# The first attention's late query projections: two in each of rounds 0 and 1, or one in each of rounds 0 to 3

### What is the reference?

```python
for start in range(0, S, W):                   # S = 1024, W = 512
    wq = q[:, :, start:end, :]
    scores = jnp.einsum('bhqd,bhkd->bhqk', wq, k[:, :, :end, :]) * scale
    mask = jnp.triu(jnp.ones((ws, end), dtype=bool), k=1)
    scores = jnp.where(mask[None, None], neg, scores)
    attn = jax.nn.softmax(scores, axis=-1)
    outs.append(jnp.einsum('bhqk,bhkd->bhqd', attn, v[:, :, :end, :]))
x = _layernorm(x + out @ Wo.T)                 # then five more such sublayers
```

### What was edited?

The late projections 4 to 7 were issued two to a round in rounds 0 and 1, after the last two turns of the round before and ahead of the attends. They are now issued one to a round in rounds 0, 1, 2 and 3, at the same place within the round. Nothing else differs; the folded output weights of the flow attention are in both kernels. With `Q_SLOTS = 4`, `W = 2` and `C = 4`, the bound `W * C - Q_SLOTS` is 4.

```diff
         if 1 <= i <= len(GROUPS):
             steps += [("a_turn", i - 1, 2), ("a_turn", i - 1, 3)]
-        if i < W:
-            steps += [("a_query", W * C // 2 + 2 * i), ("a_query", W * C // 2 + 2 * i + 1)]
+        if i < W * C - Q_SLOTS:
+            steps.append(("a_query", Q_SLOTS + i))
         if i >= 2:
             steps += of_two_ago[(i - 2) % 5]
```

### What does the profiler show before the change?

How to read it: one execution, slowest core, us unless ns; L and a number is a source line. 1 busy time by engine, 2 the same in 40 slices (tenths; PEclk the granted TensorE clock), 3 DMA queues, 4 the chain that set the end, 5 groups by cost and what they waited for, 6 DMA issues and landing times.

```text
span 2663.0 us, 36977 instructions
## 1 busy us (share of the span) xinstructions
PE 2360.4 (89%) x12984; PEld 1307.9 (49%) x13000; DVE 1578.1 (59%) x3089; ACT 1243.6 (47%) x2858; POOL 702.1 (26%) x1001
## 2 busy tenths in 40 slices
PE   8889999988888999998888999988888899999776
PEld 3555544445465544444546554444454655444343
DVE  4664634468676561557867655065786746516588
ACT  5753311268574422127857441222885733122395
POOL 0002321037401232013820213101480021410266
PEclk9999999999999999999999999999999999999888
DMA  8001100010300200000030111001003010100000
GB/s 294 17 10 53 46 16 32 0 48 9 109 18 10 70 28 16 32 16 32 9 125 2 49 31 28 32 16 48 1 17 117 2 57 23 44 0 1 0 1 32
DMA packets 58987, 99.41 MB, mean 37 GB/s; under 512 B 13364, under 2 KB 13748, under 8 KB 58296
## 3 DMA queue, kind: packets, MB, share of 16 engines
q1 hardware_dynamic: 58808, 97.06, 10.9%
HBM read 88.66 MB, written 8.39 MB: 36 GB/s over the span
## 4 chain that ended last, share of the span: by engine, by line
PE 67%; DVE 21%; ACT 7%; issue 4%; POOL 1%; DMA 0%; DVEq 0%; POOLq 0%; ACTq 0%; SPq 0%
PE psum L378 22%; PE psum L372 18%; DVE neg_max L1064 6%; PE psum L472 3%; PE psum L456 3%; PE psum L764 2%; PE psum L522 2%; PE psum L736 2%; DVE turned L1114 2%; DVE f_a L1071 2%; ACT xT L806 1%; DVE f_top L1349 1%; PE psum L542 1%; DVE f_g L1339 1%; PE psum L593 1%
## 5 line engine op out<-in xcount | busy, mean ns | idle before, releaser
L372 PE MATMUL psum<-xT,weights 128*128 128x512 f32 x1152 | 508.8, 595 | 18.8 <-DMA weights<-in_a_k 10.3
L372 PEld LDWEIGHTS psum<-xT,weights 128*128 128x128 f32 x1152 | 214.9, 191 | 271.8 <-issue 253.4
L378 PE MATMUL psum<-weights,mixed 128*128 128x512 f32 x768 | 338.5, 596 | 0.0
L783 ACT ACTIVATE prob<-psum,neg_max 128x128 f32<-128x128 f32 (+3 forms) x512 | 264.9, 543 | 98.7 <-DVE neg_max L1064 98.7
L378 PE MATMUL psum<-weights,xT 128*128 128x512 f32 x640 | 288.8, 595 | 2.4 <-DVE recip L1252 1.6
L1387 POOL TENSOR_SCALAR var<-stats 128x1 f32<-128x1 f32 x192 | 61.2, 319 | 795.1 <-DVE stats L1015 795.1
L1064 DVE TENSOR_REDUCE neg_max<-psum 128x1 f32<-128x128 f32 (+3 forms) x512 | 211.1, 483 | 57.6 <-PE psum L461 29.4
L472 PE MATMUL psum<-ident,prob 128*128 128x128 f32 x1280 | 168.2, 274 | 83.1 <-DVE turned L1114 83.1
L1400 POOL TENSOR_TENSOR f_a<-f_a,f_z 128x256 f32<-128x256 f32 x256 | 199.3, 787 | 131.0 <-DVE f_a L1071 127.3
L378 PEld LDWEIGHTS psum<-weights,mixed 128*128 128x128 f32 x768 | 144.3, 191 | 179.6 <-issue 178.8
L806 ACT COPY xT<-psum 128x512 f32<-128x512 f32 x128 | 67.1, 595 | 333.8 <-PE psum L411 333.8
(11 more groups left out here) (243 smaller groups left out, 4069.4 us busy)
## 6 DMA issues: line engine op xcount, KB each, us to landing
xT<-in_xT SPq DMA_DIRECT2D x8, 1024.0 KB, 6.3
x<-in_x SPq DMA_DIRECT2D x8, 1024.0 KB, 7.8
out<-x SPq DMA_DIRECT2D x16, 512.0 KB, 2.8
weights<-in_a_k SPq DMA_DIRECT2D x4, 1024.0 KB, 5.5
weights<-in_a_q SPq DMA_DIRECT2D x4, 1024.0 KB, 5.0
weights<-in_a_v SPq DMA_DIRECT2D x4, 1024.0 KB, 5.0
w1f<-in_w SPq DMA_DIRECT2D x4, 1024.0 KB, 15.0
w2f<-in_w SPq DMA_DIRECT2D x4, 1024.0 KB, 17.3
```

The source lines that it names most:

```text
L372: last = mm(bank[:, 0:n], weights[weight][:, c, heads(g)], rhs(c), start=(c == 0), stop=(c == C - 1))
L378: last = mm(bank, lhsT(c), weights[weight][:, c, :], start=(c == 0), stop=(stop and c == C - 1))
L783: last = run(sb["prob"][:, slot, o:o + keys], bank[:, o:o + keys], ACT.Exp, bias=sb["neg_max"][:, n, qc, j:j + 1], accum_out=sb["a_sum"][: ...
```

### How fast was the old version?

| what | value |
|---|---|
| time, median of 3 | 2662.95 us |
| profiled execution: its time / its span | 2664.87 / 2663.0 us |
| PE busy | 2360.4 us (89%) |
| DVE busy | 1578.1 us (59%) |
| ACT busy | 1243.6 us (47%) |
| granted TensorE clock, mean | 0.975 |
| granted clock from 54 to 170 us and from 711 to 830 us | 1.00 |

### What happened to the run time?

The edit hardly moved the run time (-0.23%).

The changed kernel takes 2657.1 us, the median of 11 runs (2653.05 to 2662.91); the kernel before takes 2662.73 us in 11 runs (2660.51 to 2665.23). The ratio is 0.9977, 95% interval 0.9968 to 0.9987, so 5.6 us or 0.23% are gone, with an interval of 3.5 to 8.5 us. The profiled execution took 2657.28 us, its span is 2655.3 us at a mean granted clock of 0.976; before, the span was 2663.0 us at 0.975.

The account below looks back on a forecast made before the run. TensorE was taken to set the pace of these rounds, except for a short wait from the third on; 4.2 us added minus 5.2 gained gives -1.0 us per element, about -4.3 in four: 2658.6 us, range 2656.0 to 2661.2.

Parts of the forecast that it names:

- the return of the four score banks: Round 0's end: the next scores need all four banks back from ScalarE, so removing one projection gains 1.75 us, not 3.44.
- took this round for dense: Round 1 of each element's first attention: no TensorE wait, so removing one projection gains the whole 3.44 us.
- a wait that it fills: Rounds 2 and 3: the added projection fills about 1.35 us of TensorE idle after the attend; each round grows 2.1 us.
- The prediction's way to a slower kernel: Rounds 2 and 3: ScalarE's copy delays the turned copies, the wait returns; +1.7 us per element, 2669.8 us.
- The sum of -1.0 us per element: First attention of each element: 4.2 us added in rounds 2 and 3 minus 5.2 us gained in rounds 0 and 1.
- that nothing else would move: Outside the four rounds: same instruction count and granted clock already full in this stretch, so no other time should change.
- a difference under 0.2%: Whole kernel: time within 0.2% of the kernel before, chance 0.66; faster by over 0.2% 0.28, slower by over 0.2% 0.06.
- the predicted range: Whole kernel's time: between 2656.0 and 2661.2 us, with 8 chances in 10, around 2658.6 us.

### Why was the prediction right, and where one step failed?

**The main cause.** The late query projections now stand where TensorE would otherwise wait, and this takes 1.04 us off the 20 rounds of each batch element, 4.17 us in the four, of 5.6 us measured (2662.73 to 2657.1 us). Three things add up to it, each seen in the trace. In the first element round 0 went from 9.98 to 8.23 us, round 1 from 10.03 to 6.59, and rounds 2 and 3 grew from 5.87 and 5.88 to 7.96 and 7.97. The remaining 1.4 us, and a scatter of some 10 us between runs of one program, go with TensorE's granted clock outside these rounds, as far as the traces show (3.0 us of it in the profiled pair).

**Round 0 gives 1.75 us, not a whole projection.** The prediction held this round at its end by the return of the four score banks: predicted 1.75, measured 1.75. A projection costs 3.44 us, but ScalarE has to read the score banks to the end before the next scores may go in; its last read ends 0.14 us before they start. With only the move of one projection out of round 0 (late projections in rounds 0, 1, 1, 2) it took 8.22 us as well, and with no projection in it at all still 7.32 us, TensorE idling 3.72 us in it.

**Round 1 gives the whole 3.44 us.** The prediction took this round for dense, without a wait on TensorE, and the trace agrees (10.03 to 6.59). With only the move out of round 1 (late projections in rounds 0, 0, 1, 2) the same 3.44 us appeared, and the rounds took 1.35 us less per element, more than with the full change, since the move out of round 0 by itself costs 0.33 us.

**Rounds 2 and 3 grow by 2.1 us each.** A projection of 3.44 us against a wait that it fills: predicted 2.1, measured 2.09. It swallows the wait of 1.31 us that stood ahead of the transposes. The prediction's way to a slower kernel, that this wait returns behind ScalarE's added copy, did not come (idle time 0). The sum of -1.0 us per element was measured as -1.04. For four elements the prediction took off 4.3 us, where its own terms (1.75 + 3.44 - 2 x 2.09) make 4.0; measured were 4.17.

**What failed: that nothing else would move, since the granted clock is full in this stretch.** It is full in the attention, 1.00 before and after, but not in the stages behind it, and there it changed. In the profiled pair, 3.0 of 7.7 us come from there, with four dips to 1.2 GHz gone and two new: the window from 427 to 434 us was granted 0.79 before and 1.00 after, and the same instructions took 8.50 and 6.92 us. The change does not fix this. Run again, the same program has 0.80 in that window, and its nine runs lie at 2653.1 to 2653.6 us (mean clock 0.980), 2657.3 to 2658.3 (0.976 to 0.978) and 2662.3 to 2663.0 (0.974 and 0.975). So the chances were put too firmly on a difference under 0.2%; the size of the term for the rounds was right, and what lies beyond the rounds carried the measured time just past that bound, to 0.23%. That the total fell into the predicted range, 2656.0 to 2661.2 us, is in part luck: of the 20 runs of the changed kernel 11 lie in it, and the move out of round 1 alone, 5.4 us shorter in the rounds, measured the same time as the kernel before.

**How far the median can be trusted.** The kernels of this study; the median time is set against the kernel before that ran with each, rounds and span against the one profiled execution of the kernel before. The last column is an estimate: one straight line of time over mean granted clock, with the same slope for all, laid through the single runs of all rows and of the kernel before (it gives -1.6 us for each 0.001 of clock), and the distance of each kernel from the kernel before along it. The clock is known to 0.001 only, so a distance of 1 us is within its error.

| kernel | rounds, four elements | profiled span | median time | at equal mean clock (estimate) |
|---|---|---|---|---|
| changed | -4.2 us | -7.7 us | -5.6 us | -4.5 us |
| changed, again | -4.2 us | -7.0 us | -5.6 us | -3.3 us |
| only the move out of round 0 | +1.3 us | -9.6 us | +1.3 us | +2.7 us |
| only the move out of round 1 | -5.4 us | -4.4 us | -0.2 us | -4.0 us |
| no projection in round 0, one in round 4 | +5.7 us | +0.2 us | +3.6 us | +0.7 us |
| change in the first element alone | -1.0 us | +0.6 us | +2.1 us | -1.4 us |
| changed, 0.87 us of TensorE put back per element | -0.7 us | -7.4 us | -4.5 us | 0.0 us |

The first column, from the first maxima of round 0 to those of round 19, repeats to 0.04 us wherever the order of the rounds is the same. The next two differ from it by up to 11 us. The last column comes back to within 1.5 us of the first, but for the kernel without a projection in round 0, whose rounds themselves hold about 4.8 us of dips. Single runs say the same: at each mean clock that the kernels before and after both had (0.975 to 0.978 and 0.980), every run of the changed kernel was faster than every run of the kernel before, at 0.976 seven runs from 2657.07 to 2657.84 us against 24 from 2662.08 to 2664.23 us. The clearest case is the move out of round 1 alone: 5.4 us less in the rounds, and a time that is the same. Its ten runs had a mean clock of 0.973 or 0.974, the 52 of the kernel before that ran beside these kernels never less than 0.975. From its second batch element to the third and on to the fourth it took 652.14 and 651.93 us, as before (651.96 and 651.90); in its trace the clock falls in places where it did not before (0.83 against 1.00 from 912 to 922 us).

**What stays open.** Why the clock gives back the gain in one order and adds to it in another is not settled. With 0.87 us of transposes made twice in each element's round 1, so that the rounds took nearly as long as before the change, the median did not come back to that of the kernel before, 2659.1 against 2663.6 us. By the estimate at equal clock all of this difference is clock, and the length of the attention alone does not decide how much of it is granted. Whether the 1.4 us beyond the rounds would stay over many more runs isn't known either; both medians of the changed kernel have it, but each interval reaches down to less than the 4.17 us of the rounds.

The Trainium skill, page "TensorE: Matmul & The Clock Gate", section "What's actually happening", says that the window of the monitor behind the clock is free-running and does not start anew with a kernel. The scatter fits that, without showing it: the same program was granted 0.974 to 0.980 in nine executions.

### What carries over to other kernels?

Move work round by round in the sum: what leaves a round is worth only what the next constraint lets go (here 1.75 of 3.44 us, held by the return of PSUM banks), and what enters a round costs only what its wait does not cover (2.09 of 3.44 us). Where a change is worth a few tenths of a per cent, read its own stretch in the trace before and after, which repeats to hundredths of a microsecond, and list the granted clock of the rest; a median of ten runs can hide the effect (-5.4 us of rounds, -0.2 us of time) or show much more than it (-0.7 and -4.5 us). Comparing runs of equal mean clock brings the two nearer to each other. And the move out of the dense round alone is shorter in the rounds than the full change (30.40 against 30.75 us): a change of two parts should be judged part by part.

### What did the runs show of the hardware that was not expected?

- The distance from the second batch element's first scores to the third's, and from the third's to the fourth's, came in two lengths in all eight profiles, whatever the rounds did: 651.84 to 652.21 us, or 648.25 to 648.55 us. The kernel with the shortest rounds (115.90 us) and the one with the longest (118.66 us) both show the long one in both distances (652.14 and 651.93; 651.99 and 651.92), while the changed kernel shows 652.09 then 648.29, and in its second profile 648.25 then 652.21. The granted clock is 0.99 over every short one and 0.98 over every long one, here the two distances of the changed kernel (length, busy time and number of instructions of PE, PEld, DVE, ACT, POOL, then the granted clock, DMA share, GB/s). What picks the one or the other is not shown.

```profile
706.65:1358.74 652.09, 586.00 (x3241) 325.85 (x3245) 386.42 (x766) 304.96 (x709) 175.20 (x248) 0.98 0.10 35
1358.74:2007.03 648.29, 582.23 (x3242) 323.86 (x3246) 386.31 (x766) 304.94 (x709) 175.13 (x248) 0.99 0.11 35
```

- An idle time of 3.72 us of TensorE in round 0 was followed by a dip to 0.76 in the window from 60 to 67 us and cost about 1.2 us in each element; with 3.60 us of projection in its place the clock stayed at 1.00. The projection lengthens round 0 by 0.91 us, and still rounds 0 and 1 together take 14.82 us with it and 15.11 without.
- The dip at 427 to 434 us cost 1.58 us. In the profile of the kernel with the transposes made twice in round 1 the same dip stood there, and its span was 7.4 us shorter all the same: later dips, as at 2383 us (1.00 against 0.79), were missing, and 6.5 of the 7.4 us lie behind the rounds of the fourth element.
